# Gate and up of an FFN with LoRA as a 2x2 block product with seven multiplications

**Trace summary.** How to read it: one execution, slowest core, us unless ns; L and a number is a source line. 1 busy time by engine, 2 the same in 40 slices (tenths; PEclk the granted TensorE clock), 3 DMA queues, 4 the chain that set the end, 5 groups by cost and what they waited for, 6 DMA issues and landing times.

```text
span 284.2 us, 4112 instructions
## 1 busy us (share of the span) xinstructions
PE 273.6 (96%) x1458; PEld 232.5 (82%) x1458; DVE 137.5 (48%) x227; ACT 107.2 (38%) x178; POOL 75.2 (26%) x96
## 2 busy tenths in 40 slices
PE   6879999999999999999999989999999999999985
PEld 4559988888888888889988867788888888888863
DVE  1437678544344434543637497442443443413364
ACT  3444468324414414431536325143243244121610
POOL 2567232221121132320020498602202200000011
PEclk9999999999999999999999999999999999999995
DMA  5998726563173175530040430522421434000004
GB/s 169 328 371 226 247 93 210 178 205 143 37 217 129 37 235 198 181 138 2 0 150 0 148 111 2 166 87 82 145 106 44 148 89 169 0 0 1 2 0 148
DMA packets 14224, 35.10 MB, mean 123 GB/s; under 512 B 2276, under 2 KB 7012, under 8 KB 14212
## 3 DMA queue, kind: packets, MB, share of 16 engines
q1 hardware_dynamic: 11348, 26.72, 27.9%
q0 software_dynamic: 2864, 8.22, 9.3%
HBM read 32.84 MB, written 2.10 MB: 123 GB/s over the span
## 4 chain that ended last, share of the span: by engine, by line
PE 93%; DMA 3%; SPq 2%; DVE 1%; ACT 1%; issue 0%; DVEq 0%
PE down_ps L760 10%; PE down_ps L761 9%; PE down_ps L762 9%; PE up_ps L760 8%; PE up_ps L761 8%; PE gate_ps L760 8%; PE gate_ps L762 8%; PE up_ps L762 8%; PE gate_ps L761 8%; DMA w_raw<-w_in 3%; PE td_ps L760 3%; PE td_ps L762 3%; PE td_ps L761 3%; PE aux_ps L896 1%; PE down_ps L919 1%; PE down_ps L918 1%
## 5 line engine op out<-in xcount | busy, mean ns | idle before, releaser
L568 DVE TENSOR_TENSOR w_lo<-w_raw,w_hi 128x512 fp32r<-128x512 f32 (+2 forms) x47 | 44.1, 938 | 51.0 <-ACT ad_hi L398 36.2
L398 ACT ACTIVATE w_hi<-w_raw 128x512 fp32r<-128x512 f32 (+2 forms) x47 | 37.4, 797 | 42.8 <-PE down_ps L762 33.6
L347 POOL DMA_INDIRECT b_raw<-b_tab,idx x44 | 43.6, 990 | 24.6 <-POOL idx L343 14.6
L398 ACT ACTIVATE act_hi<-act_f 128x512 fp32r<-128x512 f32 x22 | 13.9, 631 | 69.9 <-DVE act_f L665 69.9
L665 DVE TENSOR_TENSOR act_f<-up_ps,silu 128x512 f32<-128x512 f32 x20 | 13.8, 690 | 47.1 <-issue 40.3
L760 PE MATMUL down_ps<-act_hi,w_hi 128*128 128x512 f32 x88 | 34.5, 392 | 0.0
L761 PE MATMUL down_ps<-act_lo,w_hi 128*128 128x512 f32 x88 | 34.5, 392 | 0.0
L762 PE MATMUL down_ps<-act_hi,w_lo 128*128 128x512 f32 x88 | 34.2, 389 | 0.0
L760 PE MATMUL gate_ps<-x_hi,w_hi 128*128 128x512 f32 x80 | 31.5, 394 | 1.8 <-DVE w_lo L568 1.8
L760 PE MATMUL up_ps<-x_hi,w_hi 128*128 128x512 f32 x80 | 31.6, 395 | 0.0
L343 POOL TENSOR_TENSOR idx<-idx,two_chunks 128x2 int32<-128x2 int32 x18 | 4.2, 233 | 102.6 <-DVE b_lo L568 102.6
(11 more groups left out here) (150 smaller groups left out, 550.9 us busy)
## 6 DMA issues: line engine op xcount, KB each, us to landing
w_raw<-w_in SPq DMA_DIRECT2D x19, 768.0 KB, 4.3
a_raw<-a_tab SPq DMA_DIRECT2D x23, 152.0 KB, 2.7
x_raw<-x_t SPq DMA_DIRECT2D x2, 1024.0 KB, 7.6
a_raw<-a_tab POOLq DMA_DIRECT2D x9, 152.0 KB, 5.3
x_raw<-x_t SPq DMA_DIRECT2D x4, 256.0 KB, 3.7
w_raw<-w_in SPq DMA_DIRECT2D x2, 512.0 KB, 7.6
out_t<-x_raw SPq DMA_DIRECT2D x2, 512.0 KB, 7.0
out_t<-down SPq DMA_DIRECT2D x4, 256.0 KB, 2.2
```

Of the source, the lines that this page charges most:

```text
L347: pool.indirect_dma_start(b_raw[st.slot][:, g, :], None, b_tab[:, :], bass.IndirectOffsetOnAxis(ap=at[:, g:g + 1], axis=0)).then_inc(b_loa ...
L398: return nc.scalar.activation(dst, src, ACT.Copy)
L568: return nc.vector.tensor_tensor(dst, src, raw(head), ALU.subtract)
```

**Old kernel.**

| | before |
|---|---|
| time, median of 3 runs (lowest to highest) | 286.55 us (285.53 to 287.2) |
| span of the profiled execution | 284.2 us |
| TensorE (PE) busy | 273.6 us, 96% |
| VectorE (DVE) busy | 137.5 us, 48% |
| ScalarE (ACT) busy | 107.2 us, 38% |
| GpSimd (POOL) busy | 75.2 us, 26% |
| PE's share of the chain that ended last | 93% |
| DMA | 35.10 MB, mean 123 GB/s |

**Task.**

```python
def lora_add(base, inp, A, B):
    Ab = A[layer_idx][lora_indices]
    Bb = B[layer_idx][lora_indices]
    t = jnp.einsum('bri,bni->bnr', Ab, inp)
    return base + jnp.einsum('bor,bnr->bno', Bb, t) * SCALE
gate = lora_add(jnp.einsum('bnh,fh->bnf', x, W_gate), x, A_gate, B_gate)
up = lora_add(jnp.einsum('bnh,fh->bnf', x, W_up), x, A_up, B_up)
act = jax.nn.silu(gate) * up
down = lora_add(jnp.einsum('bnf,hf->bnh', act, W_down), act, A_down, B_down)
...
logits = jnp.einsum('th,eh->te', flat, router_weight) + router_bias
scores = jax.nn.softmax(logits, axis=-1)
topk_w, topk_idx = jax.lax.top_k(scores, K_TOP)
...
out = flat * w_sum + bias_mix        # flat is down; the result is x + out
```

**Change tried.** All gate and up work of both token blocks is done first, chunk by chunk; the silu(gate)·up results of all 22 (block, chunk) pairs stay in SBUF (`act_f`), and the 22 down steps follow. For a chunk, [gate; up] of both blocks is a 2x2 product over two halves of the 512 input features and the two blocks of tokens. It is formed with seven block products in place of eight (Winograd's form): GpSimd forms four sums of weight blocks (`S1` to `S4`) for each chunk, VectorE and GpSimd form four sums of token blocks (`X1` to `X4`) once, and the results are put together by VectorE from PSUM. The LoRA terms are added to the results as before. All operands are still split into head and rest, now the sums too. The down steps split the activations, the down weights and the LoRA A rows just ahead of use. `early_hi` and `early_lo` count the pieces of the start in a fixed order (`PIECES`).

```diff
+PIECES = ("B11_0", "A11_0", "B11_1", "A11_1", "A11_2", "B21", "A12_0", "A12_1", "X1", "X2", "W_0", "X3", "B22", "X4", "B12", "W_1")
...
+            def w_sums(j):
...
+                if j > 2:
+                    pool.wait_ge(w_lo, j - 2)
+                a21 = w_raw[j % 2][:, cols_of(RAWS)]
+                nc.gpsimd.tensor_tensor(w_sum_at(S1), a21, w_block(j, A22), ALU.add).then_inc(w_sum_step, 1)
+                nc.gpsimd.tensor_tensor(w_sum_at(S3), w_block(j, A11), a21, ALU.subtract).then_inc(w_sum_step, 1)
...
+                nc.gpsimd.tensor_tensor(w_sum_at(S2), w_sum_at(S1), w_block(j, A11), ALU.subtract).then_inc(w_sum_step, 1)
...
+                nc.gpsimd.tensor_tensor(w_sum_at(S4), w_block(j, A12), w_sum_at(S2), ALU.subtract).then_inc(w_summed, 1)
...
ScalarE:
+            def step_split(i):
+                blk, j = i // FC, i % FC
...
+                    act.wait_ge(down_done, i - 1)
+                act.wait_ge(act_done[blk], j + 1)
+                act_copy(act_s(i, 0), act_f[:, blk, j, :])
+                act.wait_ge(wd_loaded[i % 2], 16 * (i // 2 + 1))
+                act_copy(wd_s(i, 0), wd_raw(i))
+                act.wait_ge(a_dn_in[blk], 16 * BB)
+                act_copy(ad_s(i, 0).rearrange("p (b r) -> p b r", r=RANK), a_down_of(i)).then_inc(step_hi, 1)
...
VectorE:
+            def u2_of(j):
...
+                add(u2, b_ps, p1[j % 2]).then_inc(u2_done, 1)
+            def u3_of(j):
...
+                add(u3, b_ps, p1[j % 2]).then_inc(u3_done, 1)
+            def c22a_of(j):
...
+                add(c22, d_ps, u3).then_inc(c22a_done, 1)
+            def c21_of(j):
...
+                add(u3, e_ps, u3).then_inc(c21_done, 1)
+            def act0_of(j):
...
+                nc.vector.tensor_tensor(act_f[:, 0, j, :], u3[:, :], s11[:, :], ALU.mult).then_inc(act_done[0], 1)
+            def c22_of(j):
...
+                add(c22, f_ps, c22).then_inc(c22_done, 1)
+            def c12_of(j):
...
+                add(c12, d_ps, u2).then_inc(c12_done, 1)
+            def act1_of(j):
...
+                nc.vector.tensor_tensor(act_f[:, 1, j, :], c22[:, :], c12[:, :], ALU.mult).then_inc(act_done[1], 1)
+            def step_split(i):
+                blk, j = i // FC, i % FC
+                dve.wait_ge(step_hi, i + 1)
+                sub(act_s(i, 1), act_f[:, blk, j, :], act_s(i, 0))
+                sub(wd_s(i, 1), wd_raw(i), wd_s(i, 0))
+                view = [ad_s(i, k).rearrange("p (b r) -> p b r", r=RANK) for k in range(2)]
+                sub(view[1], a_down_of(i), view[0]).then_inc(step_lo, 1)
...
+            b11_lo(0)
+            a1_lo("A11_0", 0, A11)
+            b11_lo(1)
+            a1_lo("A11_1", 1, A11)
+            early("A11_2")
+            sub(a11_s[1], a11_raw, a11_s[0]).then_inc(early_lo, 1)
+            x_rest(B21, 1, 0, "B21")
+            a1_lo("A12_0", 0, A12)
+            a1_lo("A12_1", 1, A12)
+            dve.wait_ge(x_in1[0], 16)
+            nc.vector.tensor_tensor(x_sum[:, 0, :, :], x_of(0, 1), x_of(0, 0), ALU.subtract).then_inc(x_sum_v, 1)
...
+            x_sum_lo(0)
+            x_sum_lo(1)
+            w_early_lo(0)
...
+            u2_of(0)
+            x_sum_lo(2)
+            x_rest(B22, 1, 1, "B22")
+            x_sum_lo(3)
...
+            u3_of(0)
+            c22a_of(0)
+            w_early_lo(1)
+            agu_split(0)
+            b_split(0)
...
+            t_gate_up(0, 0)
+            t_gate_up(0, 1)
+            c21_of(0)
+            act0_of(0)
+            agu_split(1)
+            b_split(1)
+            t_gate_up(1, 0)
+            t_gate_up(1, 1)
+            c12_of(0)
+            u2_of(1)
+            c22_of(0)
+            w_split(2)
+            b_split(2)
+            u3_of(1)
+            act1_of(0)
+            c22a_of(1)
...
+            for j in range(2, FC):
+                act1_of(j - 1)
+                u2_of(j)
+                if j + 1 < FC:
+                    w_split(j + 1)
+                    b_split(j + 1)
...
+                u3_of(j)
+                c22a_of(j)
+                c21_of(j)
+                act0_of(j)
+                c22_of(j)
+                c12_of(j)
...
+                if i == FC + 3:
+                    top_eight(PARTS[0])
+                    softmax(PARTS[0])
+                    bd_split(1)
...
TensorE:
+            def p6_of(j):
+                if j:
+                    pe.wait_ge(u3_done, j)
+                product(j, S2, X2, b_ps, True).then_inc(p6_done, 1)
+
+            def p7_of(j):
+                pe.wait_ge(u2_done, j + 1)
+                product(j, S3, X3, b_ps, False).then_inc(p7_done, 1)
...
+            def p3_of(j):
+                pe.wait_ge(c22a_done, j + 1)
+                product(j, S4, B22, d_ps, False).then_inc(w_used, 1)
...
+            early("W_0")
+            p5_of(0)
+            p6_of(0)
+            early("X3")
+            p7_of(0)
+            early("X4")
+            p4_of(0)
+            p3_of(0)
+            early("W_1")
+            p6_of(1)
+            a_x(0)
+            l11_of(0)
+            l21_of(0)
+            early("B12")
+            a_x(1)
+            l11_of(1)
+            p4_of(1)
+            l21_of(1)
+            l12_of(0)
+            l22_of(0)
+            p7_of(1)
+            p5_of(1)
+            p3_of(1)
+            l22_of(1)
+            l12_of(1)
+            for j in range(2, FC):
+                if j > 2:
+                    p1_of(j)
...
+                p6_of(j)
+                p5_of(j)
+                p2_of(j)
+                l11_of(j)
+                p7_of(j)
+                p4_of(j)
+                l21_of(j)
+                l22_of(j)
+                p3_of(j)
+                l12_of(j)
+
+            for i in range(FC):
+                step(i)
+            down_step(FC, range(HC - 1))
+            b_down(PARTS[0], range(GB))
+            td_step(FC)
+            down_step(FC, (HC - 1,)).then_inc(down_done, 1)
+            for i in range(FC + 1, STEPS):
+                step(i)
+                if i == FC + 2:
+                    router_logits(PARTS[0])
+                if i == FC + 3:
+                    turn_weights(PARTS[0])
+                if i == FC + 4:
+                    weight_sums(PARTS[0])
+                if FC + 5 <= i < FC + 9:
+                    mix_earlier(i - FC - 5)
```

More of the change, by code:

```diff
@@ L48, with piece @@
 A_GU = MATS * HC * RANK
-A_ROW = A_GU + FC * RANK
+A_DN = FC * RANK
 LORA_SCALE = 0.5
[L52 to L55, removed]
+KC = HC // 2
+HW = KC * P
+RAWS = 3
+SUMS = 4
+A11, A12, A22, S1, S2, S3, S4 = range(RAWS + SUMS)
+B11, B21, B22, X1, X2, X3, X4 = range(7)
+PIECES = ("B11_0", "A11_0", "B11_1", "A11_1", "A11_2", "B21", "A12_0", "A12_1", "X1", "X2", "W_0", "X3", "B22", "X4", "B12", "W_1")
+WARM_UP = 10
+A_POOL = 4
 RS = 6
-A_SYNC = 7
-A_ORDER = (1, 0)
+STEPS = BLOCKS * FC
 LOWEST = -3.4028235e38
[L62 to L105, removed]
+T_ORDER = ((0, 0), (0, 1), (1, 0), (1, 1), (0, 2), (1, 2))
 def t_count(blk, m):
     return T_ORDER.index((blk, m)) + 1
+def piece(name):
+    return PIECES.index(name) + 1
 class Part:
@@ L202, in build @@
[L202 to L209, removed]
+        idx = [sb(f"idx{s}", [P, GROUPS], I32) for s in range(2)]
+        row_sum = sb("row_sum", [P, TC])
+        row_inv = sb("row_inv", [P, TC])
+        top8 = sb("top8", [P, TC, 8])
@@ new lines, in build @@
+        with ExitStack() as first:
+            x_raw = sb("x_raw", [P, HC, TOKENS], home=first)
+            x_sum = sb("x_sum", [P, 4, KC, BT], home=first)
+        with ExitStack() as second:
+            agu_s = [[sb(f"agu_{k}{b}", [P, MATS * HC, BB * RANK], F32R, home=second) for k in ("hi", "lo")] for b in range(BLOCKS)]
+            a_gu = sb("a_gu", [P, BATCH, A_GU], home=second)
+        act_f = sb("act_f", [P, BLOCKS, FC, BT])
+        a_dn0 = sb("a_dn0", [P, BB, A_DN])
+        with ExitStack() as first:
+            xs = [sb(f"xs{b}", [P, 2, KC, BT], F32R, home=first) for b in range(7)]
@@ new lines, in build, with flat @@
+        a_dn1 = sb("a_dn1", [P, BB, A_DN])
+        down = sb("down", [P, HC, BT])
+        x_again = sb("x_again", [P, HC, BT])
+        x_last = sb("x_last", [P, HC, BT])
+        x_s = [sb(f"x_{k}", [P, HC, BT], F32R) for k in ("hi", "lo")]
+        logits = sb("logits", [P, TC, E])
+        probs = sb("probs", [P, TC, E])
+        rest = sb("rest", [P, TC, E])
+        wsum = sb("wsum", [P, BT])
+        a_dn = (a_dn0, a_dn1)
+        def flat(rows):
+            return rows.rearrange("p g n -> p (g n)")
@@ L286, in load_a, with load_x @@
[L286 to L292, removed]
+            def load_x(c):
+                sp.dma_start(x_raw[:, c, 0:BT], x_t[:, c, 0:BT]).then_inc(x_in[c], 16)
@@ new lines, in load_a_dn @@
+            def load_a_dn(blk, start, count):
+                which = [adapter_of(blk * BB + start + k) for k in range(count)]
+                for k in range(count):
```

(176 more changed lines are left out.)

936 lines of the change are left out of this document (493 added, 443 removed).

**Predicted.** TensorE was taken to bound the kernel before; 286.5 - 14.5 (saving) + 16 (start) + 4 (middle steps) + 6 (down) = 298 us. Predicted was 297 us, range 286 to 309, slower with chance 0.75.

**After the run.** The edit cost 9.4% of the run time.

The changed kernel takes 313.2 us (median of 4 runs, 312.07 to 314.21); the kernel before takes 286.2 us beside it (4 runs, 285.53 to 287.2). The ratio is 1.0939, 95% interval 1.09 to 1.0977. The profiled execution spans 312.0 us against 284.2 us before.

What follows compares the result with a forecast made beforehand.

Steps and rivals of the forecast that it cites:

- the start: Up to the end of the second gate-and-up step: VectorE's fixed order of work makes TensorE lose 16 us more.
- the saving: Gate and up steps: the block product takes 66 wide matmuls, 14.5 us, off TensorE's chain.
- the middle steps: Steps of 12.3 us matmuls and 9 us VectorE: GpSimd's weight sums beside VectorE cause 4 us of stalls.
- down: Down steps: the split needs over 3.5 us against 3.4 us of matmuls; with router's chain and reloads, 6 us allowed.
- The 38 us: Start: the matmul time set against VectorE's work up to the end of the second step.
- the 61 us: Start: VectorE's work with its waits until the second step can end; 46 us if it never waits.
- the 11 us lost before: Start of the kernel before: 20.6 us of TensorE work done by 31.6 us, so 11 us lost.
- the two buffers of the split: Down steps: after a buffer comes free, ScalarE's 1.6 us then VectorE's 1.9 us exceed a step's 3.4 us of matmuls.
- The reload of x and the router's chain: Down stage: the first block's reloads and the router's chain between the splits, counted within the 6 us allowed.

**Why the prediction was wrong.**

The direction was right, slower, and the size was not: 297 us with a range to 309 was forecast, 313.2 us was measured.

**The main cause of the measured outcome** is the start. Up to 78 us TensorE lost 34.0 us between its matmuls, where the kernel before lost 4.1 us; the 12.9 us that the seven products save in the whole run are far less. Its listed waits, 19.1 us, all end with VectorE or behind it, but for one of 3.9 us; 12.5 us more went to matmuls at half clock. What stands behind it was shown in part by runs: with GpSimd's sums of the start left out the down steps began 8.1 us sooner (306.3 us in all), with the split of the second block's LoRA A rows moved forward in ScalarE's and VectorE's queues 5.3 us sooner (307.2 us), with idle matmuls that held the clock at 1.00 from 14 us on 5.1 us sooner (310.7 us). These gains overlap: the first two and an edit in the down stage together took 303.2 us, and the down steps began only 7.5 us sooner, since the adapter rows, 28 loads on one queue with 4.3 us for every four, are then what everything waits for. Even with all three a gap of 6% to the kernel before remains. That these chains together make the whole of the 29.5 us was not shown: no run took them all away, and the most that one took off was 8.1 us.

**The sum, term by term.** Forecast were -14.5 us for the saving, +16 for the start, +4 for the middle steps and +6 for down, +11.5 in all. The two profiled executions give -12.9, +29.5, 0 and +11.2, +27.8 in all.

**The saving.** Forecast were 66 matmuls less, 14.5 us. Measured is 12.9 us: 1.17 us in each step. The wide matmuls of the product stand 0.232 to 0.233 us apart and not 0.2275. Why is open.

**The start, the step that failed.** The forecast added up VectorE's work from about 5 us until the second of the eleven gate-and-up steps can end, to about 61 us with its waits, against 38 us of matmuls, and put 16 us more lost time into its sum. The step ended at 78 us, and 29.5 us more were lost. The 38 us were right. The 16 us follow only if the 61 us are counted from 5 us on (66 less 38 less the 11 us lost before is 17); as the time at which the step ends they would give 12. The order of VectorE's queue was read rightly, and it did set the waits. Two things were left out of the sum. VectorE's operations were priced as if alone: beside GpSimd a 1024-wide sum took 3.39 us and not 1.22, though the forecast had a row that shows this (a 1024-wide subtraction of 2.31 us beside GpSimd) and used it for the middle steps only. With GpSimd's sums of the start left out the down steps began 8.1 us sooner. And TensorE was priced at full clock throughout: behind several of its waits the granted clock was 0.66 from 14 to 24 and from 45 to 54 us and 0.83 from 54 to 66 (wide matmuls 0.43 us apart, which is 1.2 GHz, against 0.23 at 2.4 GHz), so that these waits also slowed the matmuls behind them, on which VectorE in turn waited. With idle matmuls in these waits they began 5.1 us sooner. Taken alone the two are worth 13.2 us, close to the 13.5 us by which the term was short; but no run had both, and gains of the start did not add up elsewhere, so that they make up the whole miss is not shown.

**The middle steps.** 4 us of stalls were forecast from GpSimd's weight sums beside VectorE; there were none. From 104 to 187 us a step takes 12.63 us, and TensorE waits for nothing, though VectorE's operations there are stretched too (a 1024-wide subtraction of the LoRA rows took 1.33 us on average over the run, against 1.22 us undisturbed). VectorE is busy 9.1 us of 13: enough room. In the start the same contention is on the path, here it is not. The mechanism was there, and its price on the path was nothing.

**The down steps.** The mechanism was wrong: the two buffers of the split are enough. The forecast added listed durations, 1.6 and 1.9 us. The timelines of ACT and DVE in one down step of the changed kernel show why that is too long:

```profile
194.43 0.64 ACT L492 ACTIVATE b_hi<-act_f 128x512 fp32r<-128x512 f32 x1 [2.11 <-PE ps L1017]
194.97 0.62 ACT L492 ACTIVATE w_hi<-w_raw 128x512 fp32r<-128x512 f32 x1
195.49 0.40 ACT L492 ACTIVATE w_hi<-a_dn 128x256 fp32r<-128x256 f32 x1
195.92 0.69 DVE L708 TENSOR_TENSOR b_lo<-act_f,b_hi 128x512 fp32r<-128x512 f32 x1 [2.88 <-ACT w_hi L492]
196.53 0.68 DVE L708 TENSOR_TENSOR w_lo<-w_raw,w_hi 128x512 fp32r<-128x512 f32 x1
197.13 0.42 DVE L708 TENSOR_TENSOR w_lo<-a_dn,w_hi 128x256 fp32r<-128x256 f32 x1
```

512-wide operations on one engine start 0.52 to 0.61 us apart where 0.62 to 0.69 us is listed, and the whole split takes 3.1 us, less than a step's 3.46. In a run with two adapter loads in each step in place of four, and the same two buffers, the steps stood 3.46 to 3.49 us apart. What made the stage 11.2 us longer is something else. Four adapter loads between two weight loads made a 4.7 us period on the loading queue; with two the first ten steps took 37.0 us in place of 40.0, and the kernel 308.2 us. The reload of x and the router's chain, which the forecast did name, cost the rest: with two loads in a step a wait of 1.7 us remained behind the reload, the router made a wait of 2.4 us with a step at half clock behind it (1.6 us), and GpSimd's adding of the first block's result beside VectorE's splits made waits of 1.8 and 0.5 us.

**GpSimd beside VectorE, and the clock.** GpSimd's sum ran from 12.88 to 15.43 us, and VectorE's, issued at 13.12, ended 1.1 us after that, about its own 1.22 us. VectorE's additions from PSUM stayed at 0.69 us. The Trainium skill, SBUF — State Buffer, section SBUF: two separate sides, says that VectorE and GpSimd share a pair of ports, that whichever starts first has it for its whole instruction, and that this holds for VectorE's operations with two inputs from SBUF. The trace agrees. The granted clock had two levels in the start, with 0.43 and 0.23 us for 512 columns. The Trainium skill, TensorE: Matmul & The Clock Gate, section What's actually happening, gives 1.2 and 2.4 GHz as the two states of the clock; the trace agrees in the two levels, though the ratio of its spacings is 1.9 and not 2.

**What to carry to other kernels.**

A change that takes work off the bound engine in the steady state can lose more where nothing is steady, here 29.5 us against 12.9: work out the start as a chain of queues, with the other engines running beside each operation and the clock at its lower level behind some of the waits. When several chains of nearly one length meet there, removing one shows only the distance to the next (8.1 and 5.3 us alone, 7.5 together with a third edit), so read the new wait before adding gains. Count the loads that one queue issues as work of that queue: 4.3 us for every four adapter rows in the start and 4.7 us for a down step were limits that no engine's busy time shows.

**What the runs showed of the hardware that was not expected.**

- Half clock is not tied to the length of one wait. Behind the router's wait of 2.4 us the next step ran at 0.43 us a wide matmul in the changed kernel, and at full speed behind a wait of the same length in the kernel with the adapter loads spread. Behind a wait of 2.5 us in the down steps it was the other way round: full speed in the changed kernel, half clock in the one with idle matmuls in the start.
- In one execution of the changed kernel six wide matmuls of the product take 1.39 us (0.232 us each), and twelve of a down step 2.74 to 2.75 us (0.229 each), both at a granted clock of 1.00. What of the operands or of the order makes this is open.
